# Low passes behind the next group's high ones, one more whole tile and another order of groups, in a cross-interaction tower

**Profile.** How to read it: one execution, slowest core, us unless ns; L and a number is a source line. 1 busy time by engine, 2 the same in 40 slices (tenths; PEclk the granted TensorE clock), 3 DMA queues, 4 the chain that set the end, 5 groups by cost and what they waited for, 6 DMA issues and landing times.

```text
span 2450.1 us, 32788 instructions
## 1 busy us (share of the span) xinstructions
PE 2354.8 (96%) x8000; PEld 1498.7 (61%) x8000; DVE 2285.2 (93%) x2306; ACT 1345.9 (55%) x1598; POOL 2001.8 (82%) x1284
## 2 busy tenths in 40 slices
PE   1699999999999999999999999999999999999999
PEld 0366666666666666666666666666666666666655
DVE  2699999999999999999999999999999999999983
ACT  2355555555555555555555555555555555555552
POOL 3688888888888888888888888888888888888640
PEclk9899999999999999999999999999999999999999
DMA  8877778778778777877777788787777877877710
GB/s 176 166 210 220 178 207 220 203 186 219 220 175 220 210 198 191 219 220 174 218 214 197 192 216 220 174 219 216 195 194 216 218 175 210 226 188 201 205 56 1
DMA packets 403699, 475.43 MB, mean 194 GB/s; under 512 B 171393, under 2 KB 180609, under 8 KB 403409
## 3 DMA queue, kind: packets, MB, share of 16 engines
q1 hardware_dynamic: 304338, 310.69, 51.8%
q10 hardware_dynamic: 78864, 159.39, 20.6%
q0 software_dynamic: 20480, 5.15, 1.8%
HBM read 465.41 MB, written 9.71 MB: 194 GB/s over the span
## 4 chain that ended last, share of the span: by engine, by line
POOL 64%; issue 22%; PE 9%; DMA 2%; POOLq 1%; SPq 1%; ACT 1%; DVE 0%; DVEq 0%; ACTq 0%
POOL low L510 45%; POOL rows L480 19%; PE z L681 6%; DMA xb<-x_rows 1%; POOL index L469 1%; SPq L386 0%; DMA x_rows<-rows 0%; DMA rows<-table,index 0%; POOLq L322 0%; PE x L759 0%; ACT high L832 0%; DVE prod_pool L565 0%; PE z L778 0%; PE prod_dve L759 0%; PE z L780 0%
## 5 line engine op out<-in xcount | busy, mean ns | idle before, releaser
L510 POOL TENSOR_TENSOR low<-prod_pool,high 128x1024 fp32r<-128x1024 f32 (+1 forms) x576 | 1376.1, 2389 | 252.8 <-ACT high L832 243.6
L681 PE MATMUL z<-prod_whole,w_whole 128*128 128x512 f32 (+2 forms) x2304 | 1077.7, 594 | 53.5 <-DVE prod_whole L565 53.5
L681 PE MATMUL z<-high,w_high 128*128 128x512 f32 (+1 forms) x1856 | 940.0, 506 | 15.5 <-ACT high L832 15.4
L832 ACT ACTIVATE high<-prod_pool 128x1024 fp32r<-128x1024 f32 (+1 forms) x576 | 609.7, 1059 | 401.5 <-DVE prod_pool L565 380.9
L681 PE MATMUL z<-high,w_low 128*128 128x512 f32 (+1 forms) x1856 | 733.9, 395 | 0.0
L480 POOL DMA_INDIRECT rows<-table,index x640 | 611.4, 955 | 114.5 <-issue 89.2
L832 ACT ACTIVATE high<-prod_dve 128x1024 fp32r<-128x1024 f32 (+2 forms) x448 | 377.7, 843 | 561.9 <-DVE prod_dve L565 547.8
L681 PEld LDWEIGHTS z<-prod_whole,w_whole 128*128 128x128 f32 (+2 forms) x2304 | 437.1, 190 | 407.1 <-issue 361.5
L565 DVE TENSOR_TENSOR prod_whole<-xh,x 128x1024 f32<-128x1024 f32 (+1 forms) x512 | 583.3, 1150 | 50.7 <-ACT x L810 35.5
L565 DVE TENSOR_TENSOR prod_pool<-xh,x 128x1024 f32<-128x1024 f32 x512 | 621.7, 1214 | 3.9 <-POOL low L510 3.9
L681 PE MATMUL z<-low,w_high 128*128 128x512 f32 (+1 forms) x1728 | 557.0, 401 | 22.7 <-POOL low L510 22.7
(11 more groups left out here) (59 smaller groups left out, 405.1 us busy)
## 6 DMA issues: line engine op xcount, KB each, us to landing
xh<-x_rows SPq DMA_DIRECT2D x63, 2560.0 KB
xh<-x_rows ACTq DMA_DIRECT2D x63, 2432.0 KB
xb<-x_rows SPq DMA_DIRECT2D x128, 546.0 KB
xb<-x_rows SPq DMA_DIRECT2D x64, 468.0 KB
xa<-x_rows SPq DMA_DIRECT2D x192, 78.0 KB
rows<-table,index POOLq DMA_INDIRECT x640
xh<-x_rows SPq DMA_DIRECT2D x64, 128.0 KB
x_rows<-rows SPq DMA_DIRECT2D x256, 20.0 KB
```

What stands on the lines that cost most here:

```text
L510: pool.tensor_tensor(low[0:g.rows, g.split_slot, 0:n, :], prod_pool[0:g.rows, g.slot, 0:n, :], high[0:g.rows, g.split_slot, 0:n, :].bitcas ...
L681: return pe.matmul(z[stage][:, :], weights[0:g.rows, table[stage, g.tiles[i]], :], src[0:g.rows, i, :], start=g.begins_layer and first, st ...
L832: act.activation(high[0:g.rows, g.split_slot, 0:n, :], src[0:g.rows, 0:n, :], ACT.Copy).then_inc(high_ready, 1)
```

**Starting point.**

- time, median of 3 runs: 2449.73 us (2449.11 to 2450.12)
- profiled execution: 2451.98 us, span 2450.1 us, mean granted clock 0.994
- PE busy: 2354.8 us (96%)
- DVE busy: 2285.2 us (93%)
- POOL busy: 2001.8 us (82%)
- ACT busy: 1345.9 us (55%)
- DMA: 475.43 MB, mean 194 GB/s
- chain that ended last: POOL 64% (low parts 45%, gathers 19%), issue 22%, PE 9%
- POOL's low parts (L510): 576, mean 2389 ns; 1376.1 us
- ACT's high parts of POOL's groups (L832): 576, mean 1059 ns

**Reference program.**

```python
x0 = xk = e
for idx, (W, b) in enumerate([(w0, b0), (w1, b1), (w2, b2)]):   # W: 39 x K x 128
    z = relu(einsum('bhd,bkd,hks->bsd', x0, xk, W) + b[None, :, None])
    if idx != 2:
        xk = z[:, :64, :]; direct.append(z[:, 64:, :])
    else:
        direct.append(z)
logit = sum(concatenate(direct, axis=1), axis=-1)               # 2048 x 256
h = maximum(concatenate([logit, dense_ctx], 1) @ W_top1 + b_top1, 0)
h = maximum(h @ W_top2 + b_top2, 0)
y = h @ W_top3                                                  # 2048 x 1
```

**Modification.**

- PE takes the low passes of a split group (`behind`) after the high passes of the next split group, or before the half tile's or the layer's last group, whichever comes first; whole groups that lie between go ahead. `g.used` is the place in this order, and all waits for used products or parts go by it.
- In layer 1 one tile that was split (low part by DVE) is now whole, 7 whole tiles instead of 6; layer 2 keeps 9, layer 0 three. The groups of layers 1 and 2 stand in another order: layer 1 begins with the half tile, layer 2 with a group of POOL's and ends with two whole groups.
- `direct` has two buffers. `sum_direct` and `sum_last` of chunk c-1 come on DVE between layer 0's and layer 2's products of chunk c, no longer within layers 2 and 1.
- In the first chunk the last field is loaded first, and the second half of the fields has a semaphore of its own.

```diff
--- before.py
+++ after.py
@@ -49,17 +49,19 @@
 
 GROUPS = {
     0: [(WHOLE, 6, 1), (BY_DVE, 0, 2), (BY_POOL, 2, 2), (WHOLE, 4, 2)],
-    1: [(WHOLE, 0, 2), (BY_DVE, 2, 1), (BY_POOL, 3, 2), (WHOLE, 5, 2), (BY_DVE, 7, 2), (BY_POOL, 9, 2),
-        (BY_DVE, HALF_TILE, 1), (BY_POOL, 11, 2), (WHOLE, 13, 2), (BY_DVE, 15, 2), (BY_POOL, 17, 2)],
-    2: [(WHOLE, 0, 2), (BY_POOL, 2, 2), (WHOLE, 4, 1), (BY_DVE, 5, 2), (BY_POOL, 7, 2), (WHOLE, 9, 2),
-        (BY_POOL, 11, 2), (WHOLE, 13, 2), (BY_DVE, HALF_TILE, 1), (BY_POOL, 15, 2), (WHOLE, 17, 2)],
+    1: [(BY_DVE, HALF_TILE, 1), (BY_POOL, 0, 2), (WHOLE, 2, 2), (WHOLE, 4, 1), (BY_POOL, 5, 2),
+        (WHOLE, 7, 2), (BY_DVE, 9, 2), (BY_POOL, 11, 2), (BY_DVE, 13, 2), (BY_POOL, 15, 2),
+        (WHOLE, 17, 2)],
+    2: [(BY_POOL, 0, 2), (WHOLE, 2, 1), (WHOLE, 3, 2), (BY_POOL, 5, 2), (WHOLE, 7, 2),
+        (BY_DVE, HALF_TILE, 1), (BY_POOL, 9, 2), (BY_DVE, 11, 2), (BY_POOL, 13, 2), (WHOLE, 15, 2),
+        (WHOLE, 17, 2)],
 }
 SLOTS = {WHOLE: 3, BY_POOL: 2, BY_DVE: 1, "split": 5}
 
 SECOND = TK // 2
 
 
-SUM_AFTER, LAST_OUT_AFTER, XA_AFTER, FIRST_OUT_AFTER = 9, 5, 4, 5
+LAST_OUT_AFTER, XA_AFTER, FIRST_OUT_AFTER = 5, 4, 5
 T1, T2 = 512, 256
 CTX = 16
 MB = 512
...
@@ -103,6 +105,8 @@
         self.half = stage > 0 and first == HALF_TILE
         self.rows = 128 if stage else (LAST0 if first == T0 - 1 else JT * F)
         self.split = self.kind != WHOLE
+
+        self.used = None
         self.n = counts["all"]
         self.k = counts["split"]
         self.of_kind = counts[self.kind]
...
@@ -119,6 +123,21 @@
             users["split", self.split_slot] = self
 
 
+def in_order_of_use(groups):
+
+    behind = None
+    for g in groups:
+        late = g.split and not g.half
+        if behind and (late or g.half or g.ends_layer):
+            yield behind
+            behind = None
+        if late and not g.ends_layer:
+            behind = g
+        else:
+            yield g
+    assert not behind
+
+
 def plan():
 
 
...
@@ -127,8 +146,13 @@
     order = [(0, 0)]
     for c in range(CHUNKS):
         order += [(1, c)] + [(0, c + 1)] * (c + 1 < CHUNKS) + [(2, c)]
-    return {(stage, c): [Group(stage, c, g, counts, users) for g in range(len(GROUPS[stage]))]
-            for stage, c in order}
+    stages = {}
+    for stage, c in order:
+        begun = counts["all"]
+        stages[stage, c] = [Group(stage, c, g, counts, users) for g in range(len(GROUPS[stage]))]
+        for i, g in enumerate(in_order_of_use(stages[stage, c])):
+            g.used = begun + i + 1
+    return stages
 
 
 PLAN = plan()
...
@@ -202,7 +226,7 @@
         prod_pool = sb("prod_pool", [128, SLOTS[BY_POOL], PAIR, CN])
         high = sb("high", [128, SLOTS["split"], PAIR, CN], f32r)
         low = sb("low", [128, SLOTS["split"], PAIR, CN], f32r)
-        direct = sb("direct", [128, CN])
+        direct = [sb(f"direct{i}", [128, CN]) for i in range(2)]
         last = sb("last", [128, CN])
 
         chunk_feats = [sb(f"chunk_feats{i}", [128, 2, CB]) for i in range(2)]
...
@@ -349,10 +374,10 @@
                              ap=[[0, H], [2 * step, end - first], [1, CN]])
             engine.dma_start(xh[c.p][part * H:(part + 1) * H, first:end, :], spread).then_inc(loaded, 16)
 
-        def load_first_fields(engine, part, end):
+        def load_first_fields(engine, part):
 
             load_fields(engine, Chunk(0, 0), part, first_fields_loaded, 0, SECOND)
-            load_fields(engine, Chunk(0, 0), part, xh_loaded[0], SECOND, end)
+            load_fields(engine, Chunk(0, 0), part, second_fields_loaded, SECOND, HALF_TILE)
 
         firsts = [g for stage in range(3) for g in PLAN[stage, 0]]
         N_GROUPS = len(firsts)
...
@@ -424,11 +449,13 @@
                     sp.wait_ge(w_ready, W_READY)
                     sp.wait_ge(w_rounded, N_GROUPS)
                 if c.known and c.n == 0:
-                    load_first_fields(sp, 0, TK)
+                    for part in range(2):
+                        load_fields(sp, c, part, first_fields_loaded, HALF_TILE, TK, F - 1)
+                    load_first_fields(sp, 0)
                 else:
                     load_fields(sp, c, 0, xh_loaded[c.p], 0, TK)
 
-                load_fields(sp, c, 1, xh_loaded[c.p], HALF_TILE, TK, F - 1)
+                    load_fields(sp, c, 1, xh_loaded[c.p], HALF_TILE, TK, F - 1)
                 if not c.known or c.n >= 2:
                     store_feats(c - 2)
 
...
@@ -539,18 +566,18 @@
                     high[part, g.split_slot, 0:n, :].bitcast(f32), ALU.subtract,
                 ).then_inc(low_by_dve, 1)
 
-            def products(stage, c, spread, shared, after=None, second=None):
+            def products(stage, c, spread, shared, second=None):
 
 
                 owed = None
                 for g in groups(stage, c):
-                    if second and g.tiles[-1] >= SECOND:
+                    if second and SECOND <= g.tiles[-1] < HALF_TILE:
                         second()
                         second = None
                     if g.kind == WHOLE:
                         into = prod_whole[:, g.slot, :, :]
                         if g.before:
-                            wait_count(dve, products_used, c, g, g.before.n + 1, "all")
+                            wait_count(dve, products_used, c, g, g.before.used, "all")
                     elif g.kind == BY_POOL:
                         into = prod_pool[:, g.slot, :, :]
 
...
@@ -569,8 +596,6 @@
                     if owed:
                         low_parts(owed, c)
                     owed = g if g.kind == BY_DVE else None
-                    if g.g == SUM_AFTER and after:
-                        after()
                 assert not owed
 
             def sum_over_d(into, src, done):
...
@@ -588,7 +613,7 @@
                 if not c.known or c.n >= 2:
 
                     dve.wait_ge(feats_stored[c.p], 8 * (c.n - c.p))
-                sum_over_d(chunk_feats[c.p][:, 0, :], direct, direct_summed)
+                sum_over_d(chunk_feats[c.p][:, 0, :], direct[c.p], direct_summed)
 
             def copy_y(m):
 
...
@@ -605,18 +630,21 @@
 
                 begun = c.known and c.n == 0
                 if begun:
-                    dve.wait_ge(first_fields_loaded, 32)
+                    dve.wait_ge(first_fields_loaded, 64)
                 else:
-                    dve.wait_ge(xh_loaded[c.p], 24 * (c.n - c.p) + 48)
+                    dve.wait_ge(xh_loaded[c.p], 24 * (c.n - c.p) + 48 * c.p)
 
                 dve.wait_ge(relu_done[0], 3 * c.n + 2)
-                products(1, c, xh[c.p], xk[0], None if begun else lambda: sum_last(c - 1),
-                         (lambda: dve.wait_ge(xh_loaded[0], 48)) if begun else None)
+                products(1, c, xh[c.p], xk[0], (lambda: dve.wait_ge(second_fields_loaded, 32)) if begun else None)
                 if not (c.known and c.n == CHUNKS - 1):
                     layer0(c + 1)
+                if not begun:
+
+                    sum_direct(c - 1)
+                    sum_last(c - 1)
 
                 dve.wait_ge(relu_done[1], 3 * c.n + 2)
-                products(2, c, xh[c.p], xk[1], lambda: sum_direct(c))
+                products(2, c, xh[c.p], xk[1])
 
 
             dve.wait_ge(staged_loaded[0], 32)
...
@@ -676,40 +705,56 @@
                 if not (c.known and c.n == 0):
 
                     pe.wait_ge(relu_done[stage], (1 if stage == 2 else 3) * c.n)
+                def mm(g, weights, table, src, i, first=False, last=False):
+                    return pe.matmul(
+                        z[stage][:, :], weights[0:g.rows, table[stage, g.tiles[i]], :],
+                        src[0:g.rows, i, :], start=g.begins_layer and first,
+                        stop=g.ends_layer and last)
+
+                def whole_passes(g):
+                    wait_count(pe, products_ready, c, g, g.n + 1, "all")
+                    last = len(g.tiles) - 1
+                    for i in range(last + 1):
+                        done = mm(g, w_whole, WHOLE_TILE, prod_whole[:, g.slot, :, :], i, i == 0, i == last)
+                    done.then_inc(products_used, 1)
+
+                def half_passes(g):
+
+                    wait_count(pe, low_by_dve, c, g, g.of_kind + 1, BY_DVE)
+                    both = high[:, g.split_slot, :, :]
+                    mm(g, w_high, SPLIT_TILE, both, 0, True)
+                    mm(g, w_low, SPLIT_TILE, both, 0, last=True).then_inc(products_used, 1)
+
+                def high_passes(g):
+                    wait_count(pe, high_ready, c, g, g.k + 1, "split")
+                    for i in range(len(g.tiles)):
+                        mm(g, w_high, SPLIT_TILE, high[:, g.split_slot, :, :], i, i == 0)
+                        mm(g, w_low, SPLIT_TILE, high[:, g.split_slot, :, :], i)
+
+                def low_passes(g):
+                    made = low_by_pool if g.kind == BY_POOL else low_by_dve
+                    wait_count(pe, made, c, g, g.of_kind + 1, g.kind)
```

(69 more changed lines are left out.)

**Outcome.** The kernel now needs 1.0% less time.

The changed kernel takes 2425.77 us (median, 2424.92 to 2426.59), beside 2449.93 us (2449.11 to 2451.53) for the kernel before in the same comparison. The ratio is 0.990, with an interval of 0.9888 to 0.9913: 24.2 us less. The forecast was 2432 us, 2422 to 2445.

What follows compares the result with a forecast made beforehand. The prediction took PE alone to set the pace after the change: 35.71 less 35.46 us is 0.25 us for each of 63 chunks, 16 us, or 18 with matmuls the trace may lack. Forecast 2432 us, range 2422 to 2445.

Steps and rivals of the forecast that it cites:

- the whole tile: In the loop over chunks, one split tile made whole was to cost PE +0.16 us per chunk, giving 35.46 us.
- the prediction's mechanism: On PE, low passes taken one group later have 1 to 2.5 us more, so POOL's 2.4 us low part is hidden.
- the slack: On DVE, one 128x512 low part of 0.69 us goes from its 35.1 us per chunk, so PE alone sets the pace.
- the two sums move to where DVE waited 0.40 us: On DVE ahead of layer 2, both sums were to stand where it waited 0.40 us for ACT.
- The prediction's sum: In the loop, 35.71 us per chunk before less PE's 35.46 gives 0.25 us for each of 63 chunks, 16 us.
- a split pass at 0.233 us: On PE, split matmuls were read as starting every 0.233 us, making a split tile 0.70 us.
- The pause: PE was said to stand before low passes for about 0.4 us per chunk, the rest beside 35.3 us of matmuls.
- the prediction's own rows: PE's matmul starts, read for pass costs, with one pause before a low pass starting at 1208.00 and ending at 1208.42.
- the ends: Outside the loop, head and tail were to change by a microsecond or two.
- 2 us for matmuls that the trace may lack: In the loop's gain, a few matmuls missing from the trace would make it 18 us instead of 16.
- The prediction's strongest way to a slower kernel: Slots held longer, DVE and ACT wait, a 0.4 us pause stays, whole tile costs 10 us: 2460 us; slower had 0.05.

**Why the prediction was right, and which terms were off.**

- **What gave the time.** The main cause is that PE no longer stands before low passes: about 0.56 us per chunk of 35.77, of which the whole tile takes back 0.16; 0.393 us are left, 25 us over the loop. Before, PE stood there because it came to the low passes of a POOL group directly behind the high ones, and POOL had not yet made the low part. With the low passes alone put back behind their own high ones, all else as in the changed kernel, the time was 2459.56 us against 2425.77, and pauses of 0.55 us per chunk were back. So the prediction's mechanism, that low passes taken a group later hide the 2.4 us of POOL's low part, is shown, and its forecast of 2432 us (2422 to 2445) held by it.
- **The order of groups is needed too, and the prediction gave it no term.** With the deferral but the groups (and sums) of before, the time was 2442.72 us, only 7.4 below before: the loop fell to 35.65 us, not to PE's own 35.2. At the end of layer 2 a pause of 0.49 us remained, since no other group lay between the last POOL group's high and low passes. The changed kernel ends layer 2 with two whole groups. The sums put back alone cost nothing, and neither did the tile split again alone (both below), so the difference of 17 us between this and the changed kernel is put down to the order of the groups. Whether tile or sums cost something in the old order of groups was not tried.
- **The whole tile.** The prediction priced it at +0.16 us for PE and took it as what gives DVE the slack that lets PE set the pace. The price holds: starts 0.43 us apart, two per whole tile, and 0.232 us apart, three per split tile, give 0.86 and 0.70 us. But the slack wasn't needed: with that tile split by DVE again the time was 2427.19 us, the same. DVE's instructions of one chunk take 35.38 us then without a wait, PE's take 35.37 with the whole tile: the tile moves the limit from one engine to another of the same length.
- **The sums.** The step "the two sums move to where DVE waited 0.40 us" is wrong as a gain. DVE's wait for the relu of layer 1 is still 0.39 to 0.47 us, now behind the sums; with the sums within the layers it is 0.60 us, and the time is 2426.68 us, the same.
- **The size.** The prediction's sum, a chunk of 35.71 us before less 35.46 of PE's own work after, gave 0.25 us per chunk, 16 us; the loop gave 0.393. Both terms were off. A chunk before is 35.77 us by the distance of 58 chunks, not the 35.71 that came from counting matmuls in a window which holds no whole number of chunks. And PE's passes are 35.37 us after, where no pause is left, so 35.37 - 0.86 + 0.70 = 35.21 before, where the prediction had 35.46 (after) and 35.30 (before): it took a split pass at 0.233 us from few starts, with two decimals each, where 0.232 is the median in the loop, and 85 of them carry that to 0.1 us. The pause was thus 0.56 us, not 0.4.
- **What the prediction's own rows held.** The rows that it read hold the pause nearly whole: the low pass came 0.42 us late (1208.42 where 1208.00 was due), and the two low passes then took 0.58 us instead of 0.46, which the prediction left out: 0.54 us.
- **The ends.** For its 63 chunks the measured pace makes 24.8 us of the 25.9 by which the span is shorter, so the ends gave about one, as forecast. The forecast added 2 us for matmuls that the trace may lack; but between the two marks it holds 7021, beside 58 x 121 = 7018, so it lacks none, and that these 2 us brought the forecast nearer was luck.
- **The other side.** The prediction's strongest way to a slower kernel was that slots are held too long and DVE waits for them. It put that case at 2460 us. The changed kernel doesn't show it, but such waits are real: with the whole tile alone, in the old order of groups and without the deferral, the kernel took 2638.18 us, and DVE stood 104.9 us in all, up to 1.8 us at a time, for PE to leave one of three slots. Another 88.4 us DVE stood for ACT's output of layer 2, which came a group later because its place is a count of split groups, so the slots' own share of the 188 us is open.
- **What set the pace before.** By the trace, PE, DVE, ACT and POOL shared it. The profile's chain gave POOL 64%, which led to the thought that POOL's own row was the loop; with POOL's group put first in layer 2, 1.13 us earlier, the time was 2452.58 us, not less. Read from mark to mark, the loop went from DVE's products of layer 2 and of the start of layer 1 (15.9 us) over ACT and three low parts and three gathers of POOL (13.2), PE's passes to the layer's end (5.3) and ACT's relu (1.4) back to DVE. This way is read and not tested: no run shortened one part of it alone.

The Trainium skill, page Perfetto Trace Analysis, section Identifying the Most-Contended Engine, says that the busy share of matmuls is no good measure of how close TensorE is to its peak, since they are pipelined. The runs agree: with POOL's group first in layer 2, PE was "busy" 2038.06 of 2040 us from 200 to 2240 us, and each chunk still lost 0.55 us to pauses (35.76 us beside 35.21), 31 us in all.

What stays open: a kernel with the new order of groups, no whole tile and no deferral wasn't run, so the share of the order without the deferral is known only together with the whole tile (35.91 us per chunk, 0.14 more than the kernel before). Nor was the new end of layer 2 tried alone. The changed loads of the first chunk were in no run by themselves either, so their share of the start is not known.

**What to carry to other kernels.**

When one engine waits for a helper's second result, look for work of its own to put between the first and the second, and then check every place where there is none, the ends of layers above all: the deferral alone gave 7 us of 24. Read the pace from a mark that comes once per turn, over as many turns as there are, and an engine's own need from the distances of starts; busy shares hide pauses. Before an engine is relieved, ask which other has the same length: a tile moved from DVE to PE changed nothing here. And when a group changes its kind, look for every place that counts groups: in the old order the whole tile cost 8%, with one wait for a full set of slots and one for an output that a fixed count had moved.

**What the runs showed of the hardware.**

- A recorded matmul of a split pass lasts 0.40 us while such matmuls start 0.23 us apart. So a pause of up to about 0.17 us leaves no idle time in the rows of PE; it shows in the waits of the weight loads (50.6 us, 114 times, with the low passes at once) and in the distance of starts.
- Two low passes behind a pause took 0.56 to 0.58 us to the next start, where 0.46 is usual, so each pause cost about 0.1 us more than the delay of the first of them: in the kernel before (0.58), with the low passes at once (0.57) and with the groups of before and the deferral (0.57).
- The granted clock was 1.00 from 200 to 2240 us in all of these runs, with and without the pauses, which is the level of 2.4 GHz.
